# A two-layer gated cross-attention network in one launch: heads of four stages reordered, the norms' sums placed beside the additions

**Trace summary.** The page is one execution under the profiler, slowest core; times in us unless marked ns, Lnnn a source line. Parts: engine busy times, 40 slices in busy tenths (PEclk is TensorE's granted clock), DMA queues, the critical chain, the costliest instruction groups (busy, mean ns, idle before and its releaser), DMA issues. The chain is left out here.

```text
span 1737.2 us, 35172 instructions
## 1 busy us (share of the span) xinstructions
PE 1555.8 (90%) x11991; PEld 1275.7 (73%) x11991; DVE 1288.5 (74%) x3669; ACT 931.6 (54%) x1732; POOL 888.5 (51%) x770
## 2 busy tenths in 40 slices
PE   5899999999999999787976999999999999874984
PEld 5778888888888888686853677777777776652863
DVE  3188888888888888446566888888888888648545
ACT  2355555555555555323224777677777776612542
POOL 2256655444555551001057776677776775003756
PEclk8999999999999999998988999999999999976997
DMA  4542222333223220351020010000100015053585
GB/s 149 189 115 77 73 72 73 95 86 87 78 72 81 73 72 21 134 181 31 1 80 18 21 38 20 21 20 21 38 20 21 21 38 184 2 196 143 165 140 151
DMA packets 92721, 135.37 MB, mean 78 GB/s; under 512 B 13488, under 2 KB 73424, under 8 KB 91952
## 3 DMA queue, kind: packets, MB, share of 16 engines
q1 hardware_dynamic: 82704, 114.02, 21.6%
q0 software_dynamic: 4368, 11.41, 3.5%
q10 hardware_dynamic: 5520, 8.26, 1.3%
HBM read 107.91 MB, written 33.48 MB: 81 GB/s over the span
## 5 line engine op out<-in xcount | busy, mean ns | idle before, releaser
L528 ACT CAST a_pT_hi<-a_t 125x512 fp32r<-125x512 f32 x336 | 175.3, 595 | 275.7 <-PE a_t L477 275.7
L1439 PEld LDWEIGHTS a_t<-ident,a_probs 112*125 112x125 f32 x1536 | 204.8, 187 | 77.1 <-issue 44.9
L576 DVE CUSTOM_DVE_ANT_0 a_probs<-a_s,cx_mask_add 128x500 f32<-128x500 f32 x336 | 216.4, 673 | 46.8 <-issue 46.7
L1439 PE MATMUL a_t<-ident,a_probs 112*125 112x112 f32 x1536 | 239.9, 282 | 8.4 <-ACT a_pT L1543 5.7
L1638 DVE TENSOR_SCALAR_CACHE_REDUCE a_probs<-a_s 112x500 f32<-112x500 f32 (+1 forms) x384 | 234.6, 667 | 4.7 <-PE a_s L1416 3.4
L589 DVE TENSOR_TENSOR a_pT_lo<-a_t,a_pT_hi 125x512 fp32r<-125x512 f32 x336 | 210.7, 682 | 10.7 <-ACT a_pT_hi L528 10.5
L1551 ACT ACTIVATE a_probs<-a_probs,a_row_min 112x1484 f32<-112x1484 f32 x128 | 197.4, 1542 | 0.0
L1543 ACT COPY a_pT<-a_t 125x448 f32<-125x448 f32 x192 | 102.0, 531 | 160.1 <-PE a_t L1439 160.1
L550 ACT ACTIVATE a_probs<-a_probs,a_row_min 128x1500 f32<-128x1500 f32 x112 | 175.5, 1567 | 18.2 <-DVE a_row_min L581 18.2
L42 POOL TENSOR_TENSOR cx_cT_hi<-cx_rawT,cx_ones 128x1500 fp32r<-128x1500 f32 x16 | 43.0, 2687 | 277.9 <-DMA cx_raw<-in_ctx 277.9
L477 PEld LDWEIGHTS a_t<-ident,a_probs 128*125 128x125 f32 x1344 | 163.3, 187 | 12.3 <-ACT a_probs L550 4.2
(11 more groups left out here) (391 smaller groups left out, 3716.2 us busy)
## 6 DMA issues: line engine op xcount, KB each, us to landing
ew_routed<-in_expert_w SPq DMA_DIRECT2D x4, 3072.0 KB, 23.2
cx_rawT<-in_ctxT SPq DMA_DIRECT2D x16, 750.0 KB
cx_raw<-in_ctx SPq DMA_DIRECT2D x16, 750.0 KB
a_rawT<-in_ctxT SPq DMA_DIRECT2D x16, 750.0 KB, 4.1
y_d<-in_expert_w SPq DMA_DIRECT2D x1, 7552.0 KB, 26.2
y_d<-mx_y SPq DMA_DIRECT2D x59, 128.0 KB, 3.0
cx_q_raw<-q_d SPq DMA_DIRECT2D x16, 448.0 KB, 14.6
c_raw<-o_d SPq DMA_DIRECT2D x4, 1792.0 KB, 9.0
```

What stands on the lines that cost most here:

```text
L528: act.copy(pT_hi[unit][:, 4 * f:4 * f + 4, r * RT:(r + 1) * RT], t_ps[f][0:KT, :].rearrange("p (k t) -> p k t", t=RT)).then_inc(turn_hi, 1)
L576: ins = dve.tensor_tensor_reduce(probs[s % 2][:, keys], s_ps[c][:, 0:CK], cx.mask_add[p][:, keys], -SCALE, BIG, ALU.add, ALU.min, part_min ...
L1439: mm = pe.transpose(bank[0:KT, r * TT:(r + 1) * TT], probs[u % 2][:, r, j * KT:(j + 1) * KT], ident[0:TT, 0:TT])
```

**Timings so far.**

- device time, median of 3: 1738.64 us
- the profiled execution's own time: 1738.96 us
- its span: 1737.2 us
- PE busy: 1555.8 us, 90%
- DVE busy: 1288.5 us, 74%
- ACT busy: 931.6 us, 54%
- POOL busy: 888.5 us, 51%
- PE busy in 0 to 32 us: 14.57 us, granted clock 0.84
- PE busy in 75 to 750 us: 638.82 us, granted clock 0.99
- PE busy in 750 to 808 us: 47.86 us, granted clock 0.93
- PE busy in 875 to 960 us: 55.51 us, granted clock 0.84
- PE busy in 960 to 1500 us: 527.80 us, granted clock 1.00

**Task.**

```python
x = x + tanh(g_xattn[0]) * xattn0(layernorm(x), ctx, mask, Wq, Wk, Wv, Wo)     # 16 heads of 128, 8 kv heads
x = x + tanh(g_ffn[0])   * ffn0(layernorm(x), W1, W2, W3)      # silu(x W1) * (x W3), Hadamard of 1024, W2
x = x + tanh(g_xattn[1]) * xattn1(layernorm(x), ctx, ...)      # 16 heads of 16, norms of q and k per head,
                                                               # a second softmax over the last 16 rows
x = x + tanh(g_ffn[1])   * experts(layernorm(x), ...)          # 32 experts, 4 of them per token, one shared
```

**Change tried.** Queries' stage: Wq is loaded in a quarter, a quarter and a half (before: two halves), with x after the first quarter; the folds have eight PSUM banks, so that no fold waits for another; the turns of the first half of the rows stand between the folds, and VectorE takes them after three rests.

Closing of the first attention: the output is loaded by two batches (eight loads, three buffers); the folds have eight banks; ScalarE takes the gates after the folds and two parts; the splitting of the feed-forward weights W1 and W3 is done here, between the tiles.

Norms: a new object `RowNorms` lives through the kernel; the sums of a tile (`bn_stats`, `bn_aggr`) follow its addition in the three stages that add, and the stage behind begins with the roots.

Feed-forward: the first half's products wait for the first half's turns alone, and the first output tiles for the first half's rests.

Second attention: the first context's transpose comes in three loads; the turns of the rows are split in halves around three projections of keys, and the product with Wo for the bias stands after them; the reciprocal roots of the first batch's keys and of the queries are made together on VectorE in three portions (before: keys on GpSimd, queries on VectorE); the queries' second half is normed and turned inside iteration 0.

```diff
+class RowNorms:
+    def __init__(self, sc):
+        self.stats, self.mv = sc.sb("stats", [TT, NTILE, 6]), sc.sb("mv", [TT, NTILE, 2])
+        self.rs, self.t1, self.t2 = (sc.sb(n, [TT, NTILE]) for n in ("rs", "t1", "t2"))
+    def count(self, dve, xs, t, added, counted, averaged):
+        dve.wait_ge(added, t + 1)
+        dve.bn_stats(self.stats[:, t, :], xs[:, t, :]).then_inc(counted, 1)
+        for k in (t - 1,) if t < NTILE - 1 else (t - 1, t):
+            if k >= 0:
+                dve.wait_ge(counted, k + 1)
+                dve.bn_aggr(self.mv[:, k, :], self.stats[:, k, :]).then_inc(averaged, 1)
+    def apply(self, ch, xn, xs, ready):
+        ch.link(ch.eng.tensor_scalar(self.rs[:, :], self.mv[:, :, 1], RSQRT, EPS_LN * RSQRT, ALU.mult, ALU.add))
+        rsqrt(ch, self.mv[:, :, 1], self.rs[:, :], self.t1[:, :], self.t2[:, :])
+        for t in range(NTILE):
+            ch.eng.tensor_scalar(xn[:, t, :], xs[:, t, :], self.mv[:, t, 0:1], self.mv[:, t, 1:2], ALU.subtract, ALU.mult
+                                 ).then_inc(ready, 1)
...
 # project_queries
-        fold_ps = [sc.ps(f"fold{k}", [128, 512]) for k in range(2)]
-        tr_ps = [sc.ps(f"tr{k}", [128, 512]) for k in range(2)]
-        q_ps = [sc.ps(f"q_ps{k}", [128, 512]) for k in range(4)]
+        fold_ps = [sc.ps(f"fold{k}", [128, 512]) for k in range(8)]
+        tr_ps, q_ps = fold_ps[0:2], fold_ps[2:6]
...
-            sp.dma_start(wqT_sb[:, 0:H0 // 2, :], wq[:, 0:H0 // 2, :]).then_inc(w_loaded[0], 16)
+            sp.dma_start(wqT_sb[:, 0:H0 // 4, :], wq[:, 0:H0 // 4, :]).then_inc(w_loaded[0], 16)
             sp.dma_start(x[:, :, :], x_in.rearrange("(n p) d -> p n d", p=TT)).then_inc(x_loaded, 16)
-            sp.dma_start(wqT_sb[:, H0 // 2:H0, :], wq[:, H0 // 2:H0, :]).then_inc(w_loaded[1], 16)
+            sp.dma_start(wqT_sb[:, H0 // 4:H0 // 2, :], wq[:, H0 // 4:H0 // 2, :]).then_inc(w_loaded[1], 16)
             sp.dma_start(ident[:, :], ident_in).then_inc(id_loaded, 16)
+            sp.dma_start(wqT_sb[:, H0 // 2:H0, :], wq[:, H0 // 2:H0, :]).then_inc(w_loaded[2], 16)
...
+            for n in range(3):
+                fold_rest(n)
+            for f in range(2):
+                turn_rest(f)
+            for n in range(3, NFOLD):
+                fold_rest(n)
+            for f in range(2, FILLS):
+                turn_rest(f)
...
 # close_attention
+            load(0)
             sp.dma_start(gates[:, :], gates_in.partition_broadcast(TT)).then_inc(g_loaded, 16)
-            for k in range(4):
-                if k >= 2:
-                    sp.wait_ge(oT_ready, k - 1)
-                sp.dma_start(raw[k % 2][:, :, :, :].rearrange("c b h t -> c b (h t)"),
-                             o_d[:, k * BQ:(k + 1) * BQ, :]).then_inc(o_loaded[k], 16)
+            load(1)
+            load(2)
             sp.dma_start(x[:, :, :], x_in.rearrange("(n p) d -> p n d", p=TT)).then_inc(x_loaded, 16)
+            load(3)
             fw.load(sp)
+            for t in range(4, NTILE):
+                load(t)
...
-                if n >= 4:
-                    pe.wait_ge(fold_kept, n - 3)
+                bank = (f_ps + y_ps)[n]
...
             for t in range(NTILE):
                 dve.wait_ge(projected, t + 1)
+                if t + NB < NTILE:
+                    rest(t + NB)
                 dve.scalar_tensor_tensor(xs[:, t, :], y_ps[t % 4][0:TT, 0:D], gate[:, 0:1], x[:, t, :],
                                          ALU.mult, ALU.add).then_inc(added, 1)
+                rn.count(dve, xs, t, added, counted, averaged)
+                if t in (4, 5):
+                    fw.rest(dve, t - 4, w_rest)
...
 # feed_forward
-            act.wait_ge(fw.w_loaded, 32)
-            act.copy(w_hi[:, 1], w3[:, :, :]).then_inc(w_upper, 1)
-            act.copy(w_hi[:, 0], w1[:, :, :]).then_inc(w_upper, 1)
...
-            layer_norm(ch, xn[:, :, :], xs[:, :, :], *scratch, TT, xn_ready)
-            dve.wait_ge(w_upper, 2)
-            dve.tensor_tensor(w_lo[:, 0], w1[:, :, :], w_hi[:, 0].bitcast(F32), ALU.subtract).then_inc(w_rest, 1)
+            rn.apply(ch, xn, xs, xn_ready)
...
 # attend_heads, VectorE
+            rn.apply(ch, xn, xs, xn_ready)
+            for pos in range(3):
+                keep_keys(0, pos)
             dve.wait_ge(bias_made, 1)
...
             for t in range(NTILE):
                 keep_queries(t)
                 keep_keys(0, 3 + t)
+                if t == 3:
+                    sum_squares(0, 0)
                 if t == 4:
-                    sum_squares(0, 0)
+                    query_variances(0)
+                if t == 5:
+                    first_roots(slice(0, KEYS.start + 8 * GH))
                 if t == 6:
-                    query_variances(0)
+                    norm_queries(0)
             keep_keys(0, NKT - 1)
             sum_squares(0, 1)
-            query_variances(1)
-            ch.settle()
-            ch.link(dve.tensor_scalar(qv, qv, RSQRT / HD1, EPS_HEAD * RSQRT, ALU.mult, ALU.add))
+            first_roots(slice(KEYS.start + 8 * GH, KEYS.start + 16 * GH))
+            for pos in range(2):
+                keep_keys(1, pos)
             sum_squares(0, 2)
-            begin_norms(0)
-            rsqrt(ch, qr, qv, qt1, qt2)
-            for h in range(2):
-                qh = q[:, 4 * h:4 * h + 4, :].rearrange("p n (h e) -> p n h e", e=HD1)
-                rh = qr[:, h * NHEAD // 2:(h + 1) * NHEAD // 2].rearrange("p (n h a) -> p n h a", n=4, a=1)
-                dve.tensor_tensor(qh, qh, rh.broadcast_to([TT, 4, H1, HD1]), ALU.mult).then_inc(q_normed, 4)
-            for pos in range(AHEAD):
+            for pos in range(2, AHEAD):
                 keep_keys(1, pos)
...
+                    if t == 0 and j == 1:
+                        query_variances(1)
+                        first_roots(slice(KEYS.start + 16 * GH, KEYS.stop + NHEAD // 2))
+                    if t == 0 and j == 7:
+                        norm_queries(1)
...
 # attend_heads, TensorE
+            for f in range(CH):
+                turn_rows(f)
+            for pos in range(3):
+                project(0, pos)
+            for f in range(CH, 2 * CH):
+                turn_rows(f)
             pe.wait_ge(summed, 1)
             pe.wait_ge(hc.closing_loaded, 16)
...
             mm.then_inc(bias_made, 1)
-            for pos in range(3):
-                project(0, pos)
-            turn_tokens(pe, None, xn, xnT, [s_ps[:, 0, :], s_ps[:, 1, :]], ident, xn_ready, xn_turned, xn_kept, xn_kept)
...
-            turn_tokens(pe, None, q, qT, [s_ps[:, 0, :], s_ps[:, 1, :]], ident, q_normed, q_turned, q_turn_kept, q_turn_kept)
+            for f in range(CH):
+                turn_queries(f)
...
 # close_heads; mix_experts
+                rn.count(dve, xs, t, added, counted, averaged)
...
-            layer_norm(ch, xn[:, :, :], xs[:, :, :], *scratch, TT, xn_ready)
+            rn.apply(ch, xn, xs, xn_ready)
```

More of the change, by code:

```diff
@@ L281, in _, with fold @@
         def _(pe):
[L282 to L288, removed]
+            def fold(n):
                 for k in range(2):
@@ L295, in _, with turn @@
                 mm.then_inc(folded, 1)
[L296 to L299, removed]
+            def turn(f):
                 half, c = f // CH, f % CH
                 pe.wait_ge(xn_ready, 4 * (half + 1))
+                if f < 2:
+                    pe.wait_ge(fold_kept, f + 1)
+                else:
+                    pe.wait_ge(turn_kept, f - 1)
                 for k in range(4):
@@ L305, in _ @@
                 mm.then_inc(turned, 1)
-            pe.wait_ge(fold_kept, NFOLD)
+            pe.wait_ge(w_loaded[0], 32)
+            for n in range(NFOLD // 2):
+                if n == NFOLD // 4:
+                    pe.wait_ge(w_loaded[1], 16)
+                fold(n)
+            pe.wait_ge(id_loaded, 16)
+            for f in range(2):
+                turn(f)
+            pe.wait_ge(w_loaded[2], 16)
+            for n in range(NFOLD // 2, NFOLD):
+                fold(n)
+            for f in range(2, FILLS):
+                turn(f)
             for half in range(2):
@@ L310, in _ @@
                     n = half * H0 + h
+                    if half == 0:
+                        pe.wait_ge(fold_kept, max(h // 2 + 1, n + 3 if n < 4 else 0))
                     if n >= 4:
@@ L328, in _ @@
                 act.copy(xnT_hi[:, c, half * HALF:(half + 1) * HALF], tr_ps[f % 2][:, 0:HALF]).then_inc(turn_hi, 1)
+            for n in range(NFOLD // 2):
+                fold_upper(n)
+            for f in range(2):
+                turn_upper(f)
+            for n in range(NFOLD // 2, NFOLD):
+                fold_upper(n)
+            for f in range(2, FILLS):
+                turn_upper(f)
             for n in range(2 * H0):
@@ L340, in _, with fold_rest @@
             layer_norm(ch, xn[:, :, :], x[:, :, :], *scratch, TT, xn_ready)
-            for n in range(NFOLD):
+            def fold_rest(n):
                 dve.wait_ge(fold_hi, n + 1)
```

(80 more changed lines are left out.)

209 lines of the change are left out of this document (123 added, 86 removed).

**After the run.** Run time went down by 1.4%.

The changed kernel takes 1715.39 us, the median of four runs (1714.08 to 1717.52); the kernel before took 1738.34 beside it (1735.7 to 1741.48). The ratio is 0.9864 with an interval of 0.985 to 0.9877: 23 us faster. The prediction said 1703, in a range of 1692 to 1717.

A forecast was written before the change was run, and what follows sets the result against it. TensorE, busy 90% of the span, was taken as the bound inside long stages, with gains only at stage heads. The terms 9 + 6 + 7 + 2 + 2 + 7 + 3 = 36 us gave 1703 us, range 1692 to 1717.

The forecast's parts named there:

- Stage heads move the end: Whole kernel: TensorE idles at stage heads, barriers separate the stages, so every microsecond taken there should move the end.
- Closing, 6 us sooner: First attention's closing: with copies at once and a part half as large, the first projection should start 6 us sooner.
- Feed-forward's head, 7 us: Barrier to first feed-forward product, 16.8 us: sums and weight splits leave that stretch, so about 7 us go.
- Feed-forward's body, 2 us: Feed-forward stage: another 2 us should go from the wait ahead of the output tiles.
- Queries, first copy of a query 9 us sooner: Queries' stage: eight banks, first half turned early and x sooner put the copy at 32.8 us near 23: 9 us less.
- Second attention, 9 us: Second attention: 2 us from the 8.2 us wait for Wo, 7 us from the 9.4 us wait for all queries' norms.
- Experts' head, 3 us: Head of the experts' stage: it loses a pass of sums as large as the 2.7 us one, 3 us.
- The strongest way to end slower: Early feed-forward weight loads starve the closing, added roots in iteration 0 hold the scores: 1746 us; slower given 0.02.

**Why the time fell by 23 us and not by 36.**

The direction was right, and the main cause of the measured outcome is the pair of stages behind the first attention: with its closing and the feed-forward put back as they were, and all else changed, the kernel took 1736.71 us, a ratio of 0.9989 (0.9974 to 1.0004) to the kernel before, against 0.9864 (0.985 to 0.9877) for the whole change. About 21 of the 23 us hang on these two stages; the gains in the queries' stage and the experts are mostly offset by the second attention. The reverse, these two stages changed alone, was not run.

That the time still fell inside the forecast range, 1.6 us from its slow end, is in part luck: the misses had opposite signs. In the two traces, which are 24.9 us apart, the second attention fell 16.8 us short of its forecast and the queries' stage 4.3, while the feed-forward gave 6.4 more than its share, and the tail 4.8 on which nothing was put. The steps of the prediction, one by one:

**Stage heads move the end: right.** TensorE's busy time stayed (1555.8 and 1550.4 us), and the ends of the stages moved as their heads did.

**Closing, 6 us sooner: right.** With the first copies ahead of the gates and parts half as large, the first product began 743.72 - 723.46 = 20.3 us after the first fold before, and 13.9 after: 6.35 us. Loading the feed-forward weights among the parts did not starve the closing; its tiles took 47.5 us where they took 47.0. What was put at nothing is the work moved in here: from the first product to the barrier 1.2 us more pass than before, 0.7 of them behind the last product, where VectorE now sums and averages the last tile.

**Feed-forward's head, 7 us for the sums and the weight splits: right in cause, too small.** It fell by 10.4 us, from 16.8 to 6.5 between barrier and first product. The sums and averages, 3.4 us, and the split of W1 on VectorE, 2.3 us, are what the prediction counted. It missed what GpSimd's split did to its neighbour: before, a VectorE operation on 112x8 elements took 3.07 us in place of 0.17, and ended together with GpSimd's split of the weights. That is 2.9 us. And it missed the clock: the two groups of turns took 1.75 and 1.73 us before, and 0.93 and 1.10 after, some 1.5 us less.

**Feed-forward's body, 2 us from the wait ahead of the output tiles: right, but not all.** It fell by 5.0. That wait gave 2.6. Another 2.1 is clock, which the prediction put at nothing: before, TensorE came to its first products out of a stretch of 792 to 808 us with a granted clock of 0.74, and they followed each other every 0.37 us until 813 us, against 0.20 later. After, the stretch from the barrier to the first product ran at 1.00 (781.4 to 787.9), and they came every 0.20 us from the start.

**Queries, first copy of a query 9 us sooner by more banks, early turns and x landing sooner: wrong in size, 4.7.** Two terms failed. x came hardly sooner: it landed at 10.40 us instead of 10.80, though 512 KB less stood ahead of it in the order of issue. The loads issued behind x moved along with it: by 10.40 us the engines had moved 2.48 MB, of which the loads up to x make 1.97. And the turns in the middle of the folds were taken for pure gain. They use the banks of the first two folds, which VectorE frees only behind the norm of all rows, so that the 8.01 us wait for a bank came back as one of 5.39 us, while the second half of the folds, whose weights landed at about 14.9 us, stood behind them. With all folds ahead of the turns the first query was copied at 23.66 instead of 28.07 us, close to the 23 of the prediction; the whole kernel then took 1712.99 us, with an interval that overlaps that of the change.

**Second attention, 9 us: this is the step that failed.** The prediction said that the 9.4 us wait for the norms of all queries "mostly goes, against roots added to VectorE". It put 7 us on that and 2 us on the wait of 8.2 us for Wo. Both waits did go, but others took their places, and the stage got 7.8 us longer, 663.6 us from 655.8. At its head TensorE now stands 7.41 us for VectorE's pass over the rows, so that of the wait for Wo only 0.8 us went. (The sums of this norm already stood beside the feed-forward's additions before; only the averages, 0.64 us, were left to move.) The first scores came only 4.1 us sooner, and by the second ones this had turned into a loss of 5 us (63.7 us after the stage's start, 58.6 before): behind the first scores TensorE stood 7.09 us for a bank that VectorE empties only after the queries' second half's sums, a chain of roots and a square of GpSimd, and ran the next eight products of the scores in 2.02 us in place of 1.11. Up to the first turned probabilities 6.1 us were lost: 2.9 of them are idle time of TensorE, and 3.2 are its busy time for the same 234 products, 57.0 us at a granted clock of 0.79 where they took 53.8 at 0.83. With the whole stage in its old order, waits of 8.6 and 9.4 us and all, it took 658.0 us and the kernel 1711.64 us; the half of VectorE's small operations that was moved behind the first scores stands where it holds TensorE just as well. The intervals of the whole kernels overlap (0.9817 to 0.9863, and 0.985 to 0.9877), so that the loss rests on the lengths of the stage: 655.8 and 658.0 us in the two profiles with the old order, 661.3 to 665.7 in the six of kernels with the new one. Profiles of one and the same order differ by up to 4.4 us, so the size of the loss is known only roughly.

Two finer explanations for this loss were tried, and neither is the cause. With a portion of the key roots moved ahead of the iterations, the 7.09 us wait shrank to 2.56 and the first scores came 5.4 us later in the stage; the length stayed at 663.5. With all the first batch's key roots back on GpSimd it was 663.6; there TensorE's idle time up to the first turned probabilities fell to 28.7 us (27.7 before, 30.6 after), but its busy time rose to 58.9, at a granted clock of 0.76. What is left is the queries and the turns by halves, with the second half's sums, roots, product and turns in iteration 0, together with the three loads of the first context's transpose. Of the latter one cost shows in the traces: GpSimd's splits then fall into VectorE's pass over the rows, which takes 7.79 us, where it took 2.67 with the whole stage in its old order and one load (5.07 in the kernel before). How much the halves, the order on TensorE and the loads cost each stays open: a kernel that turns the first half early but norms both before the iterations was not tried.

**Experts' head, 3 us by the pass of sums that leaves it: about right.** The stretch from the first product of the closing to the first turn fell by 2.4 us. With the pass of sums put back it took 16.4 us, against 12.5 to 14.4 in the kernels without it, and the whole kernel 1717.96 us.

**What the sum left out.** The stretch from the experts' first turn to the end was 4.8 us shorter in the profile, in work that the change does not touch. The router's 32 products took 3.72 us in it, at a granted clock of 0.87, and 6.18 in the profiles of the kernel before (0.50) and of all the variants, with and without the moved sums; the same tail took 187.8 us before, 183.0 after, and 184.1 to 186.3 in variants. So 2.5 us of it are not a property of the change that the runs could show.

**The strongest way to end slower** had two legs. That the feed-forward weights, loaded among the parts, starve the closing did not come about. That the added work in iteration 0 holds the scores did, and it is a part of the 7.8 us that the stage gave back; it lacked the size to turn the sign.

**What to carry to other kernels.**

A wait at the head of a stage is worth its length only if the work that it waits for gets shorter or runs beside something that is not waited for next. Here a wait of 8.2 us for a load gave way to one of 7.4 us for a norm, and a wait of 8.0 us for a bank to one of 5.4 us for a bank. Before work is moved behind the first products, look for the buffer that TensorE wants after them and for what the same engine must do first. An independent product, such as the second half of a set of folds, belongs into the idle time ahead of a dependent one, not behind it: here that brought the first query 4.4 us sooner. And when a transfer is made to land earlier, ask which operation of GpSimd it releases, and onto which pass of VectorE that falls.

**What the runs showed of the hardware.**

- GpSimd's tensor operations can hold one of VectorE's until they end, and even a tiny one: 112x8 elements took 3.07 us instead of 0.17, up to the end of a GpSimd operation of 4.52 us. Not every VectorE operation is held: inside the same GpSimd operation eight averages (BATCH_NORM_AGGREGATE) took 0.64 us, as they did in the queries' stage with GpSimd idle. A scaling of 112x256 took 1108 ns in the median and up to 1410 while GpSimd split operands in pieces of 1.07 to 1.25 us, and 407 ns alone. The Trainium skill, "SBUF — State Buffer", section "Who interferes with whom", says of this that whichever issues first gets the shared pair for the whole instruction, and names `tensor_scalar` among the operations that can take both ports; the trace agrees.
- The clock after idle stretches is part of what a wait costs: behind waits of 7.09, 1.02 and 2.05 us, eight products of 32x500 took 2.02 us instead of 1.11, with a granted clock of 0.61 from 901 to 918 us, an average of the levels of 1.2 and 2.4 GHz. Over the head of the second attention the same 234 products kept TensorE busy for 53.8 us at 0.83, 57.0 at 0.79 and 58.9 at 0.76.
- The clock of one and the same stretch can differ between kernels that do the same work there: the router's 32 products took 3.72 us in one profile and 6.18 in seven others. A single profile's saving of 2.5 us in such a stretch is no evidence for a change.
